# Graph network with attention: the output product and both layernorms of a batch one body later in the attention stage's software pipeline

### What does this kernel compute?

```python
h_src = x @ W_src; h_dst = x @ W_dst
e = leaky_relu(h_src[src] + h_dst[dst], 0.2)
s = einsum('ehd,hd->eh', e, attn)
alpha = softmax of s over the edges of one destination
out = segment_sum(h_src[src] * alpha, dst)          # the attention output
out = out @ W_out + b_out + x
out = (out - mean) * rsqrt(var + 1e-5) * gamma + beta   # first layernorm
x = layernorm(x + out)                                  # second layernorm
# then three layers: m = relu([x[dst], x[src]] @ psi + b), mean by dst, x = relu([x, agg] @ phi + b) + x
```

### Which lines change?

```diff
 def attend_sync(sp):
-                b, d = i.back(15), i.back(17)
+                b, d = i.back(16), i.back(18)
...
-            walk(sp, body, BATCHES, 17, reach=4, unroll=AHEAD)
+            walk(sp, body, BATCHES, 18, reach=4, unroll=AHEAD)
 def attend_tensor(pe):
-                j, m, a, b, c = i.back(1), i.back(9), i.back(10), i.back(11), i.back(12)
+                j, m, a, b, c = i.back(1), i.back(9), i.back(11), i.back(12), i.back(13)
...
-                    wait(pe, h_yev, i.n(-12))
+                    wait(pe, h_yev, i.n(-13))
...
-                    if c.fixed and c.n(11) >= BATCHES:
+                    if c.fixed and c.n(12) >= BATCHES:
                         pe.wait_ge(h_yev, c.n())
                     apart(pe)
-                    wait(pe, h_hdev, c.n(13) if not c.fixed or c.n(13) < BATCHES else BATCHES)
+                    wait(pe, h_hdev, c.n(14) if not c.fixed or c.n(14) < BATCHES else BATCHES)
...
-            walk(pe, body, BATCHES, 12, reach=4, unroll=AHEAD)
+            walk(pe, body, BATCHES, 13, reach=4, unroll=AHEAD)
 def attend_scalar(act):
-                m, a, b, d = i.back(9), i.back(10), i.back(11), i.back(13)
+                m, a, b, d = i.back(9), i.back(11), i.back(12), i.back(14)
...
-            walk(act, body, BATCHES, 13, reach=4, unroll=AHEAD)
+            walk(act, body, BATCHES, 14, reach=4, unroll=AHEAD)
 def attend_vector(dve):
-                j, p, m, a, b = i.back(1), i.back(2), i.back(9), i.back(10), i.back(11)
+                j, p, m, a, b = i.back(1), i.back(2), i.back(9), i.back(11), i.back(12)
...
-            walk(dve, body, BATCHES, 11, reach=4, unroll=AHEAD, short=1)
+            walk(dve, body, BATCHES, 12, reach=4, unroll=AHEAD, short=1)
```

### What did one profiled run look like?

How to read it: one execution, slowest core, us unless ns; L and a number is a source line. 1 busy time by engine, 2 the same in 40 slices (tenths; PEclk the granted TensorE clock), 3 DMA queues, 4 the chain that set the end, 5 groups by cost and what they waited for, 6 DMA issues and landing times.

```text
span 3034.4 us, 70091 instructions
## 1 busy us (share of the span) xinstructions
PE 2843.5 (94%) x18353; PEld 2296.5 (76%) x18353; DVE 2222.4 (73%) x5843; ACT 1722.6 (57%) x3463; POOL 1886.9 (62%) x1901
## 2 busy tenths in 40 slices
PE   5759999999999988999999989999999899999998
PEld 4657766767677757888888878888888777777776
DVE  5248887878888855666666656666666699999998
ACT  2437877778788863444444434444444366666666
POOL 1057654545555207777777767777777677777775
PEclk9979999999999998999999999999999999999999
DMA  8975655555555427787888768878788688788886
GB/s 264 374 227 158 174 156 157 163 149 166 158 163 162 125 73 207 227 233 227 232 232 234 217 192 236 235 226 232 227 233 230 180 219 219 218 219 218 219 218 168
DMA packets 552626, 619.50 MB, mean 204 GB/s; under 512 B 70802, under 2 KB 445128, under 8 KB 552370
## 3 DMA queue, kind: packets, MB, share of 16 engines
q1 hardware_dynamic: 438808, 467.67, 51.7%
q0 software_dynamic: 61936, 124.72, 17.0%
q10 hardware_dynamic: 51744, 25.70, 2.8%
HBM read 411.58 MB, written 206.21 MB: 204 GB/s over the span
## 4 chain that ended last, share of the span: by engine, by line
PE 43%; POOL 31%; issue 15%; DMA 5%; ACT 3%; DVE 1%; POOLq 1%; SPq 1%; ACTq 0%; DVEq 0%
POOL rows_b L1383 30%; DMA hs_table<-hs_out 4%; PE bank L984 4%; PE bank L1486 4%; PE bank L1494 3%; PE bank L1478 3%; PE bank L1003 3%; PE bank L995 3%; PE bank L1009 3%; PE bank L1013 3%; PE bank L1501 3%; PE bank L1502 3%; PE bank L985 3%; PE bank L989 3%; PE bank L1510 3%
## 5 line engine op out<-in xcount | busy, mean ns | idle before, releaser
L1383 POOL DMA_INDIRECT rows_b<-y_table,idx_b x1416 | 1403.2, 991 | 589.7 <-issue 402.9
L966 POOL DMA_INDIRECT frows_b<-hs_table,fidx_b x472 | 474.1, 1004 | 484.7 <-DVE fpre_b L1161 242.7
L1605 DVE TENSOR_TENSOR pre_b<-bank,rows_b 128x512 f32<-128x512 f32 x354 | 243.0, 686 | 282.0 <-issue 177.7
L1543 ACT COPY agg_b<-bank 128x424 f32<-128x424 f32 x354 | 182.6, 516 | 401.6 <-PE bank L1494 395.1
L1478 PE MATMUL bank<-psi_dst_s,xt_b 128*128 128x128 f32 x2832 | 380.5, 278 | 30.3 <-DMA xt_b<-xT 15.2
L1486 PE MATMUL bank<-z_b,to_slot 128*128 128x128 f32 x2832 | 386.8, 280 | 23.6 <-DVE pre_b L1605 22.6
L1599 DVE TENSOR_SCALAR to_node<-iota_row,dloc_c,invdeg_c 128x128 f32<-128x128 f32 x1416 | 397.8, 356 | 0.0
L1494 PE MATMUL bank<-to_node,m_b 128*128 128x128 f32 x2832 | 375.1, 275 | 2.2 <-ACT m_b L1551 2.2
L1478 PEld LDWEIGHTS bank<-psi_dst_s,xt_b 128*128 128x128 f32 x2832 | 350.1, 194 | 33.0 <-issue 27.7
L1486 PEld LDWEIGHTS bank<-z_b,to_slot 128*128 128x128 f32 x2832 | 346.3, 193 | 35.3 <-issue 27.5
L1551 ACT ACTIVATE m_b<-pre_b 128x512 f32<-128x512 f32 x354 | 222.1, 627 | 261.2 <-DVE pre_b L1605 259.7
(11 more groups left out here) (157 smaller groups left out, 4644.5 us busy)
## 6 DMA issues: line engine op xcount, KB each, us to landing
dl_b<-dloc_d SPq DMA_DIRECT2D x354, 256.0 KB
xt_b<-xT SPq DMA_DIRECT2D x354, 212.0 KB
xT<-xnew_b SPq DMA_DIRECT2D x236, 212.0 KB
y_table<-yrow_b SPq DMA_DIRECT2D x236, 192.0 KB
fdl_b<-dloc_d SPq DMA_DIRECT2D x118, 256.0 KB, 3.8
xt_in<-in_xT SPq DMA_DIRECT2D x98, 256.0 KB, 5.1
hs_table<-hs_out ACTq DMA_DIRECT2D x98, 256.0 KB, 6.8
fx_b<-in_xT SPq DMA_DIRECT2D x118, 212.0 KB, 3.0
```

Of the source, the lines that this page charges most:

```text
L966: nc.gpsimd.indirect_dma_start(frows_b[:, i.slot(AHEAD), k, :], None, hs_table, bass.IndirectOffsetOnAxis(ap=fidx_b[:, i.slot(AHEAD), k:k ...
L1383: nc.gpsimd.indirect_dma_start(rows_b[:, i.slot(UNROLL), k, :], None, table, bass.IndirectOffsetOnAxis(ap=idx_b[:, i.slot(UNROLL), k:k + 1 ...
L1605: v.tensor_tensor(pre_b[:, j.slot(2), :], wide[1][:, 0:K * D], rows_b[:, j.slot(UNROLL), :, :].rearrange("p k d -> p (k d)"), ALU.add).the ...
```

### How fast was the old version?

| | before |
|---|---|
| time, median of 3 runs | 3034.48 us (3033.2 to 3034.9) |
| profiled execution | 3036.34 us, its span 3034.4 us |
| TensorE matmul busy over the span | 2843.5 us (94%) |
| TensorE matmul busy, 800 to 1000 us | 195.50 of 200 us |
| VectorE busy, 800 to 1000 us | 166.41 us |
| ScalarE busy, 800 to 1000 us | 161.60 us |
| GpSimd busy, 800 to 1000 us | 106.92 us |
| granted TensorE clock, 800 to 1000 us | 1.00 |
| first and last start of `L984` (the full part of the attention stage) | 225.9 and 1121.1 us |

### Faster or slower?

About level: a run takes 0.36% less time than it did.

The changed kernel takes 3025.45 us (median of 7 runs, 3019.04 to 3031.65) beside 3035.65 us of the kernel before on the same chips (7 runs, 3033.2 to 3038.48): ratio 0.9964, 95% interval 0.9952 to 0.9976. It is 0.36% faster, about 11 us; the two profiled spans, 3034.4 and 3023.6 us, differ by 10.8 us.

A forecast was written before the change was run, and what follows sets the result against it. The prediction took a ring of engines, closed by TensorE's output product waiting for ScalarE's copy, to bound the attention stage. Period 16 and drain 1 us gained, extra body 4 us lost: 3034.5 - 16 - 1 + 4 = 3021.5 us, range 3008 to 3031.

The forecast's parts named there:

- The mechanism: Attention stage, output product: its 57.0 us wait for the copy goes; norm1, 0.15 us ahead of the copy, becomes releaser.
- The term of the period: Full attention bodies: period falls about 0.15 us, from 7.60 to 7.45; some 107 bodies give 16 us.
- The extra body: Attention stage, first to last batch: one more body costs about 6 us, a lighter fill body returns 2; net 4.
- The second written-out turn: TensorE's program: one more turn written out should change little; no size given.
- buffers keep their distances: Attention stage: buffers and stores keep their distances under the change; no size given.
- The way to a slower kernel: Attention stage: norm1 or ScalarE's order slips later, period stays 7.60, extra body remains, 3038.5 us; slower given 0.09.
- The better way: Output product: norm1 early enough to hide the weight load, 0.4 us a body, about 2995 us; thought less likely.

### Why was the prediction right, and where its sum was off?

**The mechanism was right.** The prediction said that the wait of the output product for ScalarE's copy of the aggregation would go, and that little would come back for it. norm1, VectorE's step that applies the first layernorm, reads the bank of the same product; it ends shortly ahead of the copy and would release TensorE instead. The main cause of the measured gain is this change of releaser: the output products stand 7.52 us apart in place of 7.61, and 117 x 0.09 = 10.5 us. In the trace after, TensorE's weight load starts before the copy ends (897.50 against 897.54 us) and 0.11 us behind norm1; 110 of the 118 loads start before their copy ends, and none did before the change. The proof is one exchange on ScalarE: the exponential that norm1 needs goes ahead of the logarithm of the second layernorm, and norm1 ends 1.93 us behind its variance and no longer 2.50. Without the change the exchange made the kernel slower (ratio 1.0016, spacing 7.68), because the copy held TensorE. With the change it brought the spacing to 7.12 us (7.33 with a group's transposes) and the time to 2991.2 us, ratio to before 0.9835.

**The term of the period was mis-sized.** It was put at 0.15 us a body, the distance between the ends of norm1 and of the copy in the trace before (913.28 and 913.43 us), which gave 16 us in the full bodies and 1 in the drain. It measured 0.09 us, in full bodies (7.61 to 7.52) and in the drain (6.08 to 5.99), and 10.5 us in all. The step left out is the handoff: TensorE starts 0.05 us behind the end of the copy on ScalarE, and 0.11 us behind the end of norm1 on VectorE. The releaser that took over costs 0.06 us more, and 0.15 - 0.06 = 0.09.

**Not the lag itself, but the copy's end, was worth this much.** With the copy placed ahead of ScalarE's second exponential, and all lags as before, the spacing was 7.52 us as well. That kernel gained less in time (ratio 0.9981); the turns of its loop, the places where it jumps back, added 21.1 us in its profile, against 11.4 in that of the changed kernel. The kernel's text shows a third way, which no run tried: TensorE waits for the copy ahead of the first matmul of the product (`L984`), which reads `fx_b`, while only the second (`L985`) reads the copy. In the trace before, the loads of `L985` began 0.46 us behind those of `L984` (906.34 and 905.88 us).

**A term was missing: the turns of the loop.** The prediction had no gain there. In the two profiles they added 17.4 us to the even spacing before and 11.4 after, so 6.0 us of the stage's gain are theirs. VectorE's second gap behind the jump is shorter (2.0 to 2.6 us before, 0.5 to 1.4 after), while ScalarE got one of 0.6 to 1.1 us. The runs speak against slack that absorbs a stall: with the second gap gone, the turns add 5.4 us at the old lags and 6.5 at the new. Nor does a cheaper turn need the change: 32 semaphore increments ahead of the stage on VectorE, at the old lags, took the turns to 5.4 us and the kernel to ratio 0.9967, at an unchanged spacing of 7.61. What decides where the second gap falls, and how long it is, stays open. Code that never runs did not move it in either kernel, though the turns then added 13.5 us in place of 11.4 at the new lags; 32 or 13 executed increments ahead of the stage took it away, the 13 although they put the loops back at their old distance from the program's start. Whether a body of slack would absorb a gap of the old length wasn't seen, since that gap could not be brought back at the new lags.

The page Runtime: NRT & Kernel Launch of the Trainium skill (Instruction fetch mechanics) says that a taken branch to code outside the window that is loaded waits for a fetch of the target. The first gap of about 2 us on VectorE and ScalarE at every jump of the trace agrees with that, though the traces show no fetch; that the second gap is a fetch too is an inference that no run here proves.

**The extra body cost less than was said, unless the start of the stage is counted.** It was put at 4 us net. The first output product starts 3.6 us later, and one interval of full length becomes one of drain length (5.99 - 7.52 = -1.5), which makes 2.1 us. The first three intervals between output products lost 1.8 us more, 3.9 in all. That part seems to go with how the code is written out, by single traces: with one turn of TensorE's program written out ahead of its loop, as before the change, the same three intervals were 2.5 us shorter in the trace. The second written-out turn was said to change little, and the time agrees: ratio 0.9966 with one, 0.9964 with two.

The prediction also said that buffers keep their distances. That is not so for `fatt_b`, the copy's destination: with two buffers and one body more until its use, a batch's copy now overwrites what the output product of its own body has read. It cost nothing here, as that product was done 5.4 us before the copy began (899.20 and 904.56 us).

**The way to a slower kernel did not come.** It had norm1 slip later, with the period left at 7.60 us and a time of 3038.5 us. norm1 kept its place in the body, 2.50 us behind the end of the variance before and after. The better way, 0.4 us a body and about 2995 us with the load hidden, was rightly tied to an earlier norm1: with norm1 0.57 us earlier the kernel took 2991.2 us, and the spacing, 7.22 us on average, was 0.39 us below that before.

Two errors nearly cancelled, and that the time came within 4 us of the forecast is partly luck: 6.5 us too much for the period (17 against 10.5), 6.0 us of the turns not foreseen. Smaller parts (the extra body, the first three intervals, the later layers) make up the rest between the 13 us forecast and the 11 measured.

### What carries over to other kernels?

When a wait is taken away, price the gain by the next condition of the same instruction, with the handoff of its own engine, and not by the idle time that the profile puts under the wait: 57.0 us were named for the copy in the kernel before, and 10.5 came back. If the next condition is a bank or buffer that a late step still reads, bring that step forward as well. Here one exchange in ScalarE's order, of no use alone, was worth three times the change itself once the lag was there.

In a kernel with long loops, take the even spacing and the turns apart before a gain of a few tenths of a per cent is put down to a change. An edit that only adds idle instructions ahead of the loop gained 0.33% here, as much as the change itself.

### What did the hardware show that was not expected?

- In the kernel before, TensorE's load started 0.05 us behind the end of ScalarE's copy in 107 of 118 bodies; in the changed kernel it started 0.11 to 0.12 us behind the end of VectorE's norm1 in 112 of 118.
- The releaser that the profile names can be wrong. In the changed kernel, at 905.05 us, it names the copy, though the load for that matmul began at 905.02, before the copy's end at 904.56 + 0.50 = 905.06. With the copy moved ahead on ScalarE it names the copy 59 times, though in a steady body the load started 0.12 us behind norm1 and 0.40 us behind the copy.
- Where a loop jumps back, VectorE and ScalarE stood still for about 2 us each, and in some kernels a second time within one body. The second stop came and went with a few idle instructions on the same engine ahead of the stage.
- In the changed kernel the regular gap ahead of the output product was a PSUM bank that another engine still had to read. The page Perfetto Trace Analysis of the Trainium skill (Optimization Strategy, under Identifying Performance Opportunities) says that such a consistent bubble can mean too few buffers. The exchange that freed the bank 0.57 us sooner, and closed the gap, agrees that the bank was what TensorE waited for; no run here gave the product a second bank.
